# A wavelet kernel on eight cores: the next batch's statistics one unit further back in VectorE's order

## The edit

The statistics of the next batch move back in VectorE's order: during unit 0 it records unit 0 alone (in batch 0 after the whole unit's additions), during unit 1 unit 1, during unit 2 units 2 and 3, and so on to unit 7 during unit 6. The shift is picked in unit 4, the sums of the moments stand in unit 6 (not 5), variance and scaling in unit 7 after range 0, and TensorE makes the matrix at range 2 of unit 7, with the channel products of the next batch after it (ranges 0, 1, then 2 to 4). ScalarE's square root stands behind all its kept ranges. In batch 0, VectorE and no longer ScalarE copies unit 1's channel products to `z`, with a semaphore of its own.

```diff
@@ -59,9 +59,10 @@
 UNITS = STRIPS
 RING = 10
 SHIFT_UNITS = UNITS // 2
-SHIFT_AT = 3
-SUMS_UNIT = UNITS - 2
-STATS = [(0, 1), (2, 3), (4,), (5,), (6,), (7,), (), ()]
+SHIFT_AT = 4
+SUMS_UNIT = UNITS - 1
+STATS = [(0,), (1,), (2, 3), (4,), (5,), (6,), (7,), ()]
+MATRIX_AT = 2
 RS = 4
 ALL = B * UNITS
 BANKS_C, BANKS_HW = 3, 4
@@ -207,6 +208,7 @@
         c_done = sem("c_done")
         stashed = sem("stashed")
         z_ready = sem("z_ready")
+        z_first = sem("z_first")
         hw_done = sem("hw_done")
         added = sem("added")
         shift_shares_ready = sem("shift_shares_ready")
@@ -225,7 +227,13 @@
 
         def z_count(b, k, j):
 
-            return c_count(b, k, j) + b * RANGES
+            if (b, k) == (0, 0):
+                return j + 1
+            return c_count(b, k, j) + (b - 1) * RANGES
+
+        def unit_of(g):
+            b, r = divmod(g, STRIPS * RANGES)
+            return (b, r % 2, r // 2) if r < 2 * RANGES else (b, *divmod(r, RANGES))
 
         def hw_count(b, n, j):
             return (b * STRIPS + n) * RANGES + j + 1
@@ -352,8 +360,11 @@
                 g = c_count(b, k, j) - 1
                 if g >= BANKS_C:
 
-                    before = g - BANKS_C
-                    pe.wait_ge(z_ready, before + 1 + before // (STRIPS * RANGES) * RANGES)
+                    before = unit_of(g - BANKS_C)
+                    if before[:2] == (0, 1):
+                        pe.wait_ge(z_first, before[2] + 1)
+                    else:
+                        pe.wait_ge(z_ready, z_count(*before))
                 for n in range(PRODUCTS[j]):
                     q = PRODUCT0[j] + n
                     for at in range(0, P, HALF):
@@ -368,7 +379,11 @@
 
             def rows_columns(b, n, j):
 
-                pe.wait_ge(z_ready, z_count(b, n + 1, j))
+                if (b, n) == (0, 0):
+                    pe.wait_ge(z_ready, z_count(0, 0, j))
+                    pe.wait_ge(z_first, j + 1)
+                else:
+                    pe.wait_ge(z_ready, z_count(b, n + 1, j))
                 g = hw_count(b, n, j) - 1
                 if g >= BANKS_HW:
 
@@ -412,9 +427,9 @@
                             rows_columns(b, n, j)
                         if n + 1 == STRIPS and b + 1 < B:
 
-                            if j == 0:
+                            if j == MATRIX_AT:
                                 channel_matrix(b + 1)
-                            for r in ((), (0,), (1,), (2,), (3, 4))[j]:
+                            for r in ((), (), (0,), (1,), (2, 3, 4))[j]:
                                 for k in range(2):
                                     channels(b + 1, k, r)
                     if n + 2 < STRIPS:
@@ -464,7 +479,7 @@
             std(0)
             for b in range(B):
                 for j in range(RANGES):
-                    for k in range(2):
+                    for k in range(1 if b == 0 else 2):
                         put_range(b, k, j)
                     keep_first(b, j)
                 for k in range(2, STRIPS):
@@ -472,8 +487,8 @@
                         put_range(b, k, j)
                 for j in range(RANGES):
                     put_kept(b, j)
-                    if j == 2 and b + 1 < B:
-                        std(b + 1)
+                if b + 1 < B:
+                    std(b + 1)
 
         @block.vector
         def _(dve):
@@ -593,6 +608,15 @@
                 dve.wait_ge(mc_done, b + 1)
                 nc.vector.tensor_copy(mc_full[b % 2][:, :], ps_stat[:, 0:N2]).then_inc(mc_ready, 1)
 
+            def put_first(j):
+                dve.wait_ge(c_done, c_count(0, 1, j))
+                src, n = ps_c[(c_count(0, 1, j) - 1) % BANKS_C], WIDTHS[j] * 2
+                to = z[64:128, FIRST[j]:FIRST[j] + WIDTHS[j], :].rearrange("p t (r q c) -> p (t r) q c", r=2, q=2)
+                for q in range(2):
+                    ins = nc.vector.tensor_copy(to[:, :, q, :], src[q * 64:q * 64 + 64, 0:n * CO].rearrange(
+                        "p (n c) -> p n c", c=CO))
+                ins.then_inc(z_first, 1)
+
             def add_range(b, n, j):
                 v = b * UNITS + n
                 if j == 0:
@@ -629,18 +653,22 @@
             variance(0)
             scale_matrix(0)
             matrix_out(0)
+            for j in range(2):
+                put_first(j)
             for b in range(B):
                 following = b + 1 < B
                 for n in range(STRIPS):
                     ahead = n == SUMS_UNIT and following
                     for j in range(RANGES):
                         add_range(b, n, j)
-                        if ahead and j == 2:
+                        if (b, n) == (0, 0) and j + 2 < RANGES:
+                            put_first(j + 2)
+                        if ahead and j == 0:
                             variance(b + 1)
                             scale_matrix(b + 1)
-                        if following and n == SUMS_UNIT + 1 and j == 0:
+                        if ahead and j == MATRIX_AT:
                             matrix_out(b + 1)
-                        if following:
+                        if following and (b, n) != (0, 0):
                             for u in STATS[n]:
 
                                 for piece in (range(2 * j, min(2 * j + 2, RANGES)) if u + 1 == UNITS else (j,)):
@@ -649,6 +677,10 @@
                             sum_moments(b + 1)
                         if following and n == SHIFT_AT and j == 2:
                             pick_shift(b + 1)
+                    if (b, n) == (0, 0):
+                        for j in range(RANGES):
+                            for u in STATS[0]:
+                                unit_stats(UNITS + u, j)
                     if n == 0 and following:
                         extra_stats(b + 1)
                     if n + 2 == SHIFT_AT and following:
```

## What the kernel has to compute

```python
def _gn(v, G=32, eps=1e-5):            # group norm over H, W and the 8 channels of a group
    g = v.reshape(B_, H_, W_, G, C_ // G)
    m = jnp.mean(g, axis=(1, 2, 4), keepdims=True)
    s = jnp.var(g, axis=(1, 2, 4), keepdims=True)
    return ((g - m) / jnp.sqrt(s + eps)).reshape(v.shape)

def _L0_conv_ref(x, h):                # inverse wavelet step (8 taps) along H, W and C in turn
    h0, h1 = h[::-1], sign * h
    out = x
    for axis in range(1, x.ndim):
        s, w = jnp.split(out, 2, axis=axis)
        out = _recon_axis(s, w, h0, h1, axis)
    return out

x = x + _L0_conv_ref(_gn(x), L0_conv_h)   # x: (4, 256, 256, 256) float32
```

## Baseline

| | before |
|---|---|
| time, median of 3 runs | 432.0 us (429.59 to 433.53) |
| the profiled execution's own time | 432.2 us |
| its span on the slowest core (core 4) | 430.7 us |
| spans of all cores | 420.0 to 430.7 us |
| PE busy | 362.2 us (84%) |
| DVE busy | 237.9 us (55%) |
| ACT busy | 201.2 us (47%) |
| chain that ended last | PE 56%, DMA 13%, issue 8%, ACT 7%, DVE 5% |

### Profiler output for the unedited kernel

How to read it: one execution, slowest core, us unless ns; L and a number is a source line. 1 busy time by engine, 2 the same in 40 slices (tenths; PEclk the granted TensorE clock), 3 DMA queues, 4 the chain that set the end, 5 groups by cost and what they waited for, 6 DMA issues and landing times.

```text
span 430.7 us, 14925 instructions; the slowest of 8 cores (420.0 to 430.7 us)
## 1 busy us (share of the span) xinstructions
PE 362.2 (84%) x6200; PEld 347.2 (81%) x6200; DVE 237.9 (55%) x521; ACT 201.2 (47%) x386; POOL 20.3 (5%) x42
## 2 busy tenths in 40 slices
PE   0001997899999989979999979989998899999996
PEld 0001896899999989979999969979998899999995
DVE  3689506895555519597536419596356423333333
ACT  0010098144446695414447685424447594444471
POOL 0000300000000000000000000000000000000000
PEclk9999999899999999999999999999999999999999
DMA  7999999879999799999999899998996555545425
GB/s 225 323 337 328 332 337 322 344 202 330 355 298 300 288 287 301 319 308 354 332 313 318 308 272 289 319 318 302 331 309 229 197 208 202 214 181 208 176 100 197
DMA packets 17058, 120.71 MB, mean 280 GB/s; under 512 B 2400, under 2 KB 2912, under 8 KB 5344
## 3 DMA queue, kind: packets, MB, share of 16 engines
q1 hardware_dynamic: 12528, 87.25, 64.5%
q0 software_dynamic: 4464, 32.51, 18.9%
HBM read 86.20 MB, written 33.55 MB: 278 GB/s over the span
## 4 chain that ended last, share of the span: by engine, by line
PE 56%; DMA 13%; issue 8%; SPq 7%; ACT 7%; DVE 5%; POOL 1%; ACTq 0%; DVEq 0%; POOLq 0%
PE ps_hw L379 41%; PE ps_c L360 14%; DMA x_ring<-x 10%; ACT z L442 7%; DMA masks_sb<-masks 4%; SPq L261 3%; DVE records L489 3%; SPq L263 2%; DVE resid L609 2%; SPq L269 0%; PE ps_stat L327 0%; PE ps_stat L342 0%; POOL taps_sb L301 0%; SPq L268 0%; DVE sums L524 0%
## 5 line engine op out<-in xcount | busy, mean ns | idle before, releaser
L442 ACT ACTIVATE z<-ps_c 64x384 f32<-64x384 f32 (+1 forms) x320 | 162.1, 507 | 162.6 <-PE ps_c L360 157.6
L379 PE MATMUL ps_hw<-m_hw,z 128*64 128x112 f32 (+1 forms) x3296 | 225.6, 265 | 6.7 <-DVE resid L609 3.7
L379 PEld LDWEIGHTS ps_hw<-m_hw,z 128*64 128x64 f32 (+1 forms) x3296 | 214.3, 151 | 12.7 <-issue 8.7
L609 DVE TENSOR_TENSOR resid<-ps_hw,resid 128x496 f32<-128x496 f32 (+2 forms) x160 | 98.8, 618 | 136.9 <-PE ps_hw L379 135.6
L360 PE MATMUL ps_c<-mc_full,x_ring 115*64 115x96 f32 x2816 | 134.6, 248 | 15.0 <-issue 8.4
L360 PEld LDWEIGHTS ps_c<-mc_full,x_ring 115*64 115x64 f32 x2816 | 123.8, 137 | 22.4 <-issue 20.7
L489 DVE BATCH_NORM_STATS2 records<-x_ring 128x6 f32<-128x512 f32 (+1 forms) x192 | 114.6, 637 | 38.8 <-DMA x_ring<-x 38.4
L319 POOL DMA_DIRECT2D out<-resid x31 | 16.7, 537 | 355.1 <-DVE resid L613 355.1
L327 PE MATMUL ps_stat<-shares,ones 128*128 128x18 f32 (+1 forms) x16 | 3.3, 286 | 31.7 <-DVE shares L529 31.7
L327 PEld LDWEIGHTS ps_stat<-shares,ones 128*128 128x128 f32 x16 | 2.6, 204 | 32.4 <-issue 31.8
L387 PE MATMUL ps_hw<-ones 128*128 128x128 f32 x64 | 10.3, 337 | 10.6 <-DVE records L489 10.6
(11 more groups left out here) (27 smaller groups left out, 22.4 us busy)
## 6 DMA issues: line engine op xcount, KB each, us to landing
x_ring<-x SPq DMA_DIRECT2D x24, 1408.0 KB, 13.7
resid<-resid_in SPq DMA_DIRECT2D x32, 1024.0 KB, 9.6
out<-resid POOLq DMA_DIRECT2D x31, 1024.0 KB, 10.1
x_extra<-extra SPq DMA_DIRECT2D x4, 1504.0 KB, 15.6
x_ring<-x SPq DMA_DIRECT2D x8, 640.0 KB, 20.7
x_ring<-x SPq DMA_DIRECT2D x6, 768.0 KB, 20.0
x_ring<-x SPq DMA_DIRECT2D x2, 512.0 KB, 21.7
out<-resid SPq DMA_DIRECT2D x1, 608.0 KB, 3.3
```

What stands on the lines that cost most here:

```text
L379: mm = nc.tensor.matmul(ps_hw[g % BANKS_HW][at:at + step, i * OWN:i * OWN + N1], z[:, FIRST[j] + i, at:at + step], m_hw[:, (n + 1) % 2, :] ...
L442: ins = nc.scalar.activation(to[:, :, q, :], src[q * 64:q * 64 + 64, 0:n * CO].rearrange("p (n c) -> p n c", c=CO), ACT.Copy)
L609: ins = nc.vector.tensor_tensor(r, src[:, 0:size], r, ALU.add)
```

## Expected

TensorE was taken to bound the kernel. Core 4: 430.7 - 12 (waits for x and copies) + 18 (three turns) = 437 us; core 0: 436 us; with 1.5 us from span to time, 438 us, range 431 to 443.

## On the chip

The kernel now needs 4.2% more time.

| | before | after |
|---|---|---|
| time, median | 432.8 us (429.59 to 433.89, 4 runs) | 450.7 us (447.17 to 451.72, 4 runs) |
| ratio to before | | 1.042 (95% interval 1.037 to 1.047) |
| span, slowest core | 430.7 us | 449.5 us |
| span, least core | 420.0 us | 436.2 us |
| mean of the eight spans | 426.0 us | 441.6 us |

A forecast was written before the change was run, and what follows sets the result against it.

The forecast's parts named there:

- The turns: Between batches: channel products begin about 16.7 us after the next-to-last unit's start, before 10.35; 6 us lost per turn, 18 us.
- The waits for x: Inside batches, VectorE's waits for loads of x before statistics pieces, delaying additions: 9 to 10 us gained on core 4.
- the spread from 420 to 431 us: Spans of core 0 (420.0 us) and core 4 (430.7 us) before; forecast to become 436 and 437 us.
- The least disturbed core: Core 0, which hardly meets waits for x, gains little from their removal: 420.0 + 18 - 2 = 436 us.
- The copies in batch 0: In batch 0, VectorE's share of the copies lets TensorE run almost without gaps: 1 to 3 us gained.

## Looking back

### Why the prediction was right in its direction and wrong in its size

**The main cause** is the later chain from the statistics to the matrix at each of the three turns between batches. With the chain alone moved, the kernel before became 447.0 us (ratio 1.039); with the chain alone put back, the changed kernel went from 450.7 to 432.5 us (ratio to before 1.003). It lengthens each turn in two parts. First, the last statistics and the moment sums now run in a unit of 7.2 us of matmuls with no channel products behind it, so TensorE waits 2.3 to 2.7 us for them; with the sums one unit earlier and all else late the kernel took 442.2 us, so this part costs 8.5 us. Second, variance, scaling and the matrix product stand behind the last unit's first ranges, and everything behind the matrix is paced by ScalarE's copies; that part costs the other 9.7 us.

Where the time of a core went, in the mean of the eight cores (us; each stretch runs from the start of one unit's row products to the start of another's; 11.3 us is the usual length of a unit):

| stretch | before | after | chain alone moved | chain put back |
|---|---|---|---|---|
| start of the program to batch 0's unit 1 | 78.2 | 76.7 | 77.7 | 76.9 |
| the three turns (unit 6 to the next batch's unit 0) | 70.0 | 89.9 | 89.3 | 70.2 |
| the 17 other units of the first three batches | 199.4 | 196.3 | 195.6 | 202.0 |
| the last batch | 78.4 | 78.7 | 78.7 | 78.5 |
| span | 426.0 | 441.6 | 441.3 | 427.7 |

**The turns: right in mechanism, a little short in size.** The forecast was that the channel products would start 16.7 us after the next to last unit's row products, not 10.35, that the row products now ahead of the matrix buy nothing back, and that this costs 6 us a turn, 18 us in all. On core 5, which had no disturbance in this turn, they start 16.5 us after it (148.15 less 131.69), and the next batch's row products 28.9 us after it; on undisturbed cores before it was 22.8 us. That is 6.1 us:

```profile
131.69 7.17 PE L394 MATMUL ps_hw<-m_hw,z 128*128 128x112 f32 x88
141.19 0.38 PE L335 MATMUL ps_stat<-shares,ones 128*128 128x36 f32 x2 [2.33 <-DVE shares L544]
...
148.15 1.87 PE L371 MATMUL ps_c<-mc_full,x_ring 115*64 115x96 f32 x40 [1.13 <-DVE mc_full L609]
...
160.56 7.17 PE L394 MATMUL ps_hw<-m_hw,z 128*128 128x112 f32 x88
```

Over all cores the turns grew by 19.9 us and not 18. Most of the rest is the clock, for which the forecast had nothing: in 16 of the 24 turns it was lowered for a part of the turn, and those took 30.4 us in the mean, the other 8 took 29.1 us. Before, it was lowered in 4 of 24.

**The waits for x: the step that failed.** The sum took 9 to 10 us off the slowest core for VectorE's waits for x in the early and last statistics, 12 us with the copies, and treated this gain as independent of the later turns. No such gain reached the slowest core: its span is 449.5 us, 18.8 us above 430.7. Three things were wrong in it.

First, it took one core's loss for that of the slowest core in general. On core 4, the slowest before, units behind late x did run 8.4 us over the usual length, close to the forecast (here and below less gaps without a releaser and less an estimate for the lower clock, half of the time at it); one of them began at 181.76 and the next at 196.30 us, 14.5 us instead of 11.3:

```profile
181.76 1.79 PE L379 MATMUL ps_hw<-m_hw,z 128*128 128x112 f32 x14
184.11 3.26 PE L379 MATMUL ps_hw<-m_hw,z 128*128 128x112 f32 x26 [0.57 <-DVE resid L609]
...
190.54 1.37 PE L379 MATMUL ps_hw<-m_hw,z 128*64 128x112 f32 x24 [1.60 <-DVE resid L609]
...
196.30 7.15 PE L379 MATMUL ps_hw<-m_hw,z 128*128 128x112 f32 x88
```

But in the mean of the eight cores it was 3.8 us, and 3.9 us on core 7, which was 0.2 us faster than core 4 before and is the slowest after. TensorE's own table of waits behind VectorE's additions shows less still (4.1 us on core 4, 1.6 us in the mean), because a part stands there under the moment sums, which came late by 1.05 us at one unit, and the rest, it seems, in idle times too short to be listed:

```profile
PE ps_hw L379 <- DVE resid L609: 3.7, 4, 1.6
...
PE ps_hw L379 <- DVE resid L613: 0.4, 2, 0.2
```

Second, the gain was not that of the new order of the early statistics. With the chain alone moved and the early statistics at their old places, the loss behind late x was already down to 0.3 us a core: after the longer turns the loads of the early units had landed, and unit 7's statistics stood a unit later. With the new early order and the chain put back, it was 3.5 us a core, because the waits came back where units 5 and 6 were recorded together, and the gaps without a releaser in these other units grew from 1.2 to 4.3 us. The later early statistics alone gave 0.9% more time than before. So the gain hung on the loss.

Third, other delays took its place. In the change no unit is late behind x on any core, and on core 4 the other units became 7.1 us shorter; with turns 19.3 us longer, a start 2.7 us longer and a last batch 1.4 us shorter it went to 444.2 us. In the mean of the cores the other units gained only 3.1 us.

**The slowest core is the most disturbed of eight, whatever disturbs it.** The forecast took the spread from 420 to 431 us for waits for x and let it vanish. It stayed: 436.2 to 449.5 us. On the new slowest core, core 7, the three turns are the shortest of the eight cores (88.2 us together), but its other units ran 12.0 us over their usual length, against 1.4 us on core 5, the least. It lost 9.4 us in gaps without a releaser in the whole span (core 5: 1.8 us), and it ran matmuls at a lower clock, part of them right behind the waits of the turn. Its windows (from:to, us, then busy us of PE, PEld, DVE, ACT, POOL, PEclk, DMA share, GB/s):

```profile
137.00:144.00 7.00, 7.00 (x92) 6.78 (x89) 4.78 (x9) 5.88 (x12) 0.00 (x0) 1.00 1.02 392
147.00:153.00 6.00, 6.00 (x84) 5.81 (x83) 3.82 (x14) 0.20 (x1) 0.53 (x1) 0.72 0.96 311
167.00:177.00 10.00, 10.00 (x105) 9.73 (x103) 5.22 (x10) 3.20 (x6) 0.00 (x0) 0.75 0.93 283
```

A mean of 0.72 is a mixture of the full clock (2.4 GHz) and half of it (1.2 GHz); from 149 to 151 us it was 0.50. The 80 row products behind the wait took 5.72 us here and 4.05 us at the next turn, where the clock stayed full. Most of that 1.7 us was hidden, as TensorE would have waited for the scaled matrix anyway: the channel products began 16.8 us after unit 6's row products, 0.3 us later than on core 5. The 88 row products of the next batch's first unit took 9.51 us and not 7.17. From unit 6's row products to the end of that unit's, this turn took 3.3 us more than on core 5. The page "TensorE: Matmul & The Clock Gate" of the Trainium skill, section "What's actually happening", says that the engine's clock is at 1.2 GHz after an idle spell and at 2.4 GHz after sustained work. The trace agrees with both levels; which turns are hit varies (the same 2.3 us wait left core 5's clock full in this turn and had core 7's lowered). No run filled these waits with other matmuls, so what the clock cost in the time is read from the rows, not tried.

**The least disturbed core: the number came out, in part by luck.** 420.0 + 18 - 2 = 436 us was forecast for core 0, which hardly met waits for x; the least span after is 436.2 us, but on core 5. Core 0 took 443.2 us in that execution. On core 5 the turns are 21.4 us longer than on core 0 before, and its start and its other units 5.1 us shorter, so two terms were off by about 3 us each and cancel.

**The copies in batch 0: about right for their place, open for the time.** 1 to 3 us were forecast. From the first matrix copy to the row products of unit 1 it took 22.5 us in the mean of the cores (20.7 to 23.9) and before 24.1 us (23.5 to 25.0), so 1.5 us less. With the copies alone, in the old order of the statistics, the kernel took 436.9 us, because they then wait behind statistics whose x has not landed. In the change the statistics of batch 0's unit 0 stand behind all of that unit, and the copies meet no such wait.

### What to carry to other kernels

Before a chain is moved back to escape late loads, count its distance to the consumer: here more than 6 us a turn were lost, and the late loads had cost 3.8 us a core in the whole program. Price a wait by what the bottleneck engine lost to it, from one fixed point of its work to the next, and on all cores: VectorE waited 22.6 us a core for x, TensorE's table of waits showed 1.6 us, and its units ran 3.8 us over. Ask whether the gain would come without the loss: here the lateness of the chain itself removed the waits. Where the slowest of eight cores decides, taking away one disturbance of one core lets the next one set the time. A copy that the bottleneck needs may stand in an in-order queue only ahead of work that waits for loads.

### What the runs showed of the hardware

VectorE runs strictly in its order: a ready copy from PSUM waited until two statistics pieces, 3.77 and 2.66 us late with their x, were through. The Trainium skill, "TensorE: Matmul & The Clock Gate", section "Architectural detail: the array is 16× 32×32, not 1× 128×128", says that VectorE's queue is strictly first in, first out; the trace agrees.

The gaps of TensorE that show no releaser (3.5 to 10.5 us a core before, 7.0 to 14.4 us with the chain put back) hardly changed when 22.0 of 120.7 MB of traffic were left out (10.1 to 8.9 us), while the waits for x vanished. They were smaller, 4.6 us, in the kernel after, whose TensorE stands waiting for other things more. What they are no run here shows.

The clock of TensorE fell to its lower level, 0.50 of the full one, behind a wait of 2.33 us within otherwise dense work on one core, and stayed full behind the same wait on another. Turns with the lower clock in them were 4 of 24 before, 5 with the chain put back, 14 with the moment sums one unit earlier, 16 in the kernel after and 17 with the chain alone moved. So it is not the wait for the sums alone that lowers it: with the sums early, that wait is gone, and the waits of about 1 us for the scaled matrix, its copy and ScalarE remain.
